# Multilevel attention with the context turned and projected among the scores, and local layers whose first rows are fetched in the stage before

## What was changed

In the multilevel stage the scores are split into near and far ones. The context of tile t - 1 is turned right behind the second turn of the probabilities, its projection stands between the near and the far scores, and ScalarE copies the turned context behind the second turned tile. In the local layers the buffers for the first rows and chunks move out of the stages into `Layer`. The attention stage loads the first two chunks of the gated stage before its last tile; the gated stage loads the first two row tiles of the next attention before its last two chunks (and the `mirror` stage those of the first layer); each loader's stage waits for the transfers to land before it ends.

```diff
@@ -1395,7 +1395,7 @@
                         mm = pe.matmul(to, xs[:, at % 2, w * NEAR:w * NEAR + P], wv[:], start=True, stop=True)
                     mm.then_inc(s_full[bank], 1)
 
-                def scores(t, at):
+                def near_scores(t, at):
 
                     if not (isinstance(t, int) and t == 0):
                         pe.wait_ge(s_sub, t * 5 - 1)
@@ -1410,6 +1410,8 @@
                                 pe.matmul(p_s[h][w * NEAR:(w + 1) * NEAR, group * WIDE:(group + 1) * WIDE],
                                           q[rows, group, here:here + NEAR], k[rows, group, here:here + WIDE],
                                           start=False, stop=(group == GROUPS - 1))
+
+                def far_scores(t, at):
                     if not (isinstance(t, int) and t == 0):
                         pe.wait_ge(s_sub, t * 5)
                     pe.wait_ge(s_kx, t + 1)
@@ -1478,19 +1480,20 @@
                             turn_back(t - 1)
                         turn(b, j, 0)
                         turn(b, j, 1)
+                        if not first(b, j):
+                            turn_context(t - 1)
                         extras(b, "E", j, after2[1], t + 3)
                         if j == 3:
                             cleaned(b, "I7", 2)
                         if j == TB - 1:
                             cleaned(b, "I7", TB - 1)
-                        scores(t + 1, after[1])
+                        near_scores(t + 1, after[1])
+                        if not first(b, j):
+                            out_project(t - 1)
+                        far_scores(t + 1, after[1])
                         turn(b, j, 2)
                         turn(b, j, 3)
-                        if not first(b, j):
-                            turn_context(t - 1)
                         turn(b, j, 4)
-                        if not first(b, j):
-                            out_project(t - 1)
 
                 pe.wait_ge(s_in, INS * 16)
                 for item in range(ITEMS):
@@ -1505,7 +1508,8 @@
                 values(None, "V", 0, 0, 1)
                 cleaned(None, "K", len(CHUNKS) - 1)
                 cleaned(None, "E", 0)
-                scores(0, 0)
+                near_scores(0, 0)
+                far_scores(0, 0)
                 sequences(pe, seq)
                 mix(BATCH - 1, TB - 1)
                 turn_back(NT - 1)
@@ -1581,10 +1585,10 @@
                         exponentials(b, j)
                         keep_turned(b, j, 0)
                         keep_turned(b, j, 1)
+                        if not first(b, j):
+                            keep_context(t - 1)
                         keep_turned(b, j, 2)
                         keep_turned(b, j, 3)
-                        if not first(b, j):
-                            keep_context(t - 1)
                         keep_turned(b, j, 4)
 
                 act.wait_ge(s_in, INS * 16)
@@ -2127,6 +2131,20 @@
         self.gain = sb("gain", [P, 2])
         self.w2 = sb("w2", [P, FT, D])
         self.b2 = sb("b2", [P, D])
+        self.rows = sb("rows", [P, 2, D])
+        self.chunk = sb("chunk", [P, 2, TC, D])
+
+    def load_rows(self, sp, source, t, s, s_done):
+        row = t * P + (t >> 3) + 1
+        sp.dma_start(self.rows[:, s, 0:LOCAL_DH], source[bass.ds(row, P), 0:LOCAL_DH]).then_inc(s_done, 16)
+        sp.dma_start(self.rows[:, s, LOCAL_DH:D], source[bass.ds(row - 1, P), LOCAL_DH:D]).then_inc(s_done, 16)
+
+    def load_chunk(self, sp, source, c, s, s_done):
+        row = c * CH + (c >> 1) + 1
+        sp.dma_start(self.chunk[:, s, :, 0:D // 2],
+                     source[bass.ds(row, CH), 0:D // 2].rearrange("(j p) d -> p j d", p=P)).then_inc(s_done, 16)
+        sp.dma_start(self.chunk[:, s, :, D // 2:D],
+                     source[bass.ds(row - 1, CH), D // 2:D].rearrange("(j p) d -> p j d", p=P)).then_inc(s_done, 16)
 
     def load_attention(self, sp, g, layer, s_done):
         sp.dma_start(self.scales[:], g.dram["L3_ffn_scales"][bass.ds(layer, 1), :, :].rearrange("a k d -> (a k d)")
@@ -2154,7 +2172,8 @@
     with Phase(nc, "mirror") as ph:
         zero = ph.sb("zero", [BATCH, D])
         maskin = ph.sb("maskin", [P, 2, 2 * WINDOW])
-        s_zero, s_st, s_layer, s_rotary, s_scaled, s_kept = (ph.sem(n) for n in ("zero", "st", "layer", "rotary", "scaled", "kept"))
+        s_zero, s_st, s_layer, s_rotary, s_scaled, s_kept, s_rows = (
+            ph.sem(n) for n in ("zero", "st", "layer", "rotary", "scaled", "kept", "rows"))
         with nc.Block() as block:
             @block.gpsimd
             def _(pool):
@@ -2184,6 +2203,9 @@
                 for m in g.mirrors:
                     sp.dma_start(m[0:BATCH * (SEQ + 1)].rearrange("(n s) d -> n s d", s=SEQ + 1)[:, 0, :], zero[:]).then_inc(s_st, 16)
                 sp.wait_ge(s_st, 16 * (BATCH + 2))
+                for t in range(2):
+                    ly.load_rows(sp, g.mirrors[0], t, t, s_rows)
+                sp.wait_ge(s_rows, 64)
                 sp.wait_ge(s_rotary, 32)
                 sp.wait_ge(s_layer, 48)
                 ph.clear_before(sp)
@@ -2193,9 +2215,8 @@
 def local_attention(nc, g, layer):
     source, target = g.mirrors
     ly = g.layer
-    wqkv, wo, mask16, ident16, table, kept = ly.wqkv, ly.wo, ly.mask16, ly.ident16, ly.table, ly.kept
+    wqkv, wo, mask16, ident16, table, kept, slot = ly.wqkv, ly.wo, ly.mask16, ly.ident16, ly.table, ly.kept, ly.rows
     with Phase(nc, "loc") as ph:
-        slot = ph.sb("slot", [P, 2, D])
         sT = ph.sb("sT", [P, 2, P])
         rot = ph.sb("rot", [P, 4, HH, LOCAL_DH])
         part = ph.sb("part", [P, 4, HH, LOCAL_DH])
@@ -2221,7 +2242,7 @@
         p_s = [ph.ps(f"s{i}", [P, CH]) for i in range(2)]
         p_o = [ph.ps(f"o{i}", [P, CH]) for i in range(2)]
         p_x = [ph.ps(f"x{i}", [P, CH]) for i in range(2)]
-        s_layer, s_clear = ph.sem("layer"), ph.sem("clear")
+        s_layer, s_clear, s_chunk = ph.sem("layer"), ph.sem("clear"), ph.sem("chunk")
         s_slot, s_full, s_clean = ph.two("slot"), ph.two("full"), ph.two("clean")
         s_w, s_mul, s_sq, s_vc, s_add = (ph.sem(n) for n in ("w", "mul", "sq", "vc", "add"))
         s_red, s_floor, s_pow, s_kn, s_qn, s_kp = (ph.sem(n) for n in ("red", "floor", "pow", "kn", "qn", "kp"))
@@ -2269,16 +2290,9 @@
         with nc.Block() as block:
             @block.sync
             def _(sp):
-                def load(t, s):
-                    row = first_row(t)
-                    sp.dma_start(slot[:, s, 0:LOCAL_DH], source[bass.ds(row, P), 0:LOCAL_DH])\
-                      .then_inc(s_slot[s], 16)
-                    sp.dma_start(slot[:, s, LOCAL_DH:D], source[bass.ds(row - 1, P), LOCAL_DH:D])\
-                      .then_inc(s_slot[s], 16)
-
                 def next_load(t, s):
                     sp.wait_ge(s_full[1], use(1, "SH", t - 2) + 1)
-                    load(t, s)
+                    ly.load_rows(sp, source, t, s, s_slot[s])
 
                 def own(t, s):
 
@@ -2309,8 +2323,6 @@
                                  g.x_tok[:, bass.ds(t, 1), :].rearrange("p a d -> p (a d)")).then_inc(s_st, 16)
 
                 def prologue():
-                    load(0, 0)
-                    load(1, 1)
                     ly.load_ffn(sp, g, layer, s_layer)
                     next_load(2, 0)
                     next_load(3, 1)
@@ -2328,11 +2340,16 @@
                     if more(t, 2):
                         cross(t + 1, 1 - s)
                         own(t + 2, s)
+                    elif more(t, 1):
+                        sp.wait_ge(s_st, 16 * (2 * CH // P))
+                        for c in range(2):
+                            ly.load_chunk(sp, target, c, c, s_chunk)
 
                 loop(sp, prologue, body)
                 store(NT - 1)
                 sp.wait_ge(s_st, 16 * NT)
                 sp.wait_ge(s_layer, 80)
+                sp.wait_ge(s_chunk, 64)
                 ph.clear_before(sp)
 
             @block.tensor
@@ -2343,7 +2360,8 @@
                         pe.wait_ge(s_clean[b], n)
 
                 def shifted(t, s, k):
-                    pe.wait_ge(s_slot[s], (k + 1) * 32)
+                    if not isinstance(t, int) or t > 1:
+                        pe.wait_ge(s_slot[s], k * 32)
                     fill(1, "SH", t)
                     pe.transpose(p_x[1][:, 0:P], slot[:, s, :], g.ident[:]).then_inc(s_full[1], 1)
 
@@ -2738,9 +2756,8 @@
 def gated_ffn(nc, g, layer):
     target, source = g.mirrors
     ly = g.layer
-    w1, b1, gain, w2, b2 = ly.w1, ly.b1, ly.gain, ly.w2, ly.b2
+    w1, b1, gain, w2, b2, slot = ly.w1, ly.b1, ly.gain, ly.w2, ly.b2, ly.chunk
     with Phase(nc, "gff") as ph:
-        slot = ph.sb("slot", [P, 2, TC, D])
         total = ph.sb("total", [P, 2, TC])
         mean = ph.sb("mean", [P, 2, TC])
         power = ph.sb("power", [P, 2, TC])
@@ -2756,7 +2773,7 @@
         p_g = [ph.ps(f"g{i}", [P, CH]) for i in range(2)]
```

(19 more changed lines are left out.)

## The program it belongs to

```python
def _mla(q, k, v, m, p, L):                # m = 64, p = 8, L = 4, 16 heads of 8
    ...
    Kls.append(_pool(k, s)); Vls.append(_pool(v, s))          # s = m * 2**l // p
    ...
    S = jnp.einsum('bcqd,bckd->bcqk', Qc, Kwin)               # near scores
    ...
    Al = jnp.einsum('bcwd,bcpd->bcwp', q.reshape(bh, nbl, w, d), Kprev)   # far scores, each level
    ...
    maxes = jnp.stack([A.max(axis=-1) for A in As], axis=-1)
    mn = maxes.min(axis=-1, keepdims=True)
    exps = [jnp.exp(A - mn) for A in As]
    ...
    return out                             # sum over levels of the shares times values
return o @ W_proj + b_proj

def shift_tokens(t):
    a, s = jnp.split(t, 2, -1)
    s = jnp.pad(s, ((0, 0), (1, 0), (0, 0)))[:, :-1]
    return jnp.concatenate([a, s], -1)
...
for i in range(DEPTH):                     # DEPTH = 6
    x = attn_layer(shift_tokens(x), Wqkv[i], q_scale[i], k_scale[i], Wo[i]) + x
    x = ffn_layer(shift_tokens(x), ln_g[i], ln_b[i], W1[i], b1[i], W2[i], b2[i]) + x
```

## The kernel as it stood

| | |
|---|---|
| median of three runs | 7226.78 us (7215.28 to 7232.24) |
| the profiled execution's own time | 7226.01 us |
| its span | 7224.2 us |
| TensorE (PE) busy | 6046.1 us, 84% |
| VectorE (DVE) busy | 4906.8 us, 68% |
| ScalarE (ACT) busy | 3472.9 us, 48% |
| GpSimd (POOL) busy | 3044.5 us, 42% |
| mean granted TensorE clock | 0.922 of full |
| multilevel stage, 2309 to 2866 us | PE busy 448.95 us of 557.00, DVE 269.54, ACT 239.10, granted clock 0.88 |

### Its profile

How to read it: one execution, slowest core, us unless ns; L and a number is a source line. 1 busy time by engine, 2 the same in 40 slices (tenths; PEclk the granted TensorE clock), 3 DMA queues, 4 the chain that set the end, 5 groups by cost and what they waited for, 6 DMA issues and landing times. The chain is left out here.

```text
span 7224.2 us, 223906 instructions
## 1 busy us (share of the span) xinstructions
PE 6046.1 (84%) x85514; PEld 4018.9 (56%) x85514; DVE 4906.8 (68%) x8518; ACT 3472.9 (48%) x5724; POOL 3044.5 (42%) x1935
## 2 busy tenths in 40 slices
PE   7999999752997787759987997899699879978995
PEld 4666666531774555536654665566466546655663
DVE  4888888246114545458976896798489768967985
ACT  4888888211333444225543553455355435534552
POOL 0000000000001000138865884788388658847882
PEclk7999999775998987779999999999899999999998
DMA  4000000000000000013322332233233323322332
GB/s 141 18 18 18 18 20 15 15 2 24 0 0 9 2 2 2 6 40 71 74 68 59 73 75 67 62 73 72 60 72 73 76 55 73 73 65 63 75 72 57
DMA packets 383168, 335.62 MB, mean 46 GB/s; under 512 B 175527, under 2 KB 270026, under 8 KB 381642
## 3 DMA queue, kind: packets, MB, share of 16 engines
q1 hardware_dynamic: 382794, 330.40, 18.2%
HBM read 79.26 MB, written 50.34 MB: 18 GB/s over the span
## 5 line engine op out<-in xcount | busy, mean ns | idle before, releaser
L2684 POOL TENSOR_TENSOR loc_rnorm<-loc_floor,minus_half 128x16 f32<-128x16 f32 x384 | 1117.5, 2910 | 278.7 <-DVE loc_floor L2498 257.0
L2358 PE MATMUL loc_p_w<-layer_wqkv,loc_sT 128*128 128x512 f32 x2304 | 1175.1, 619 | 15.7 <-DVE loc_part L2485 15.0
L2676 POOL TENSOR_TENSOR loc_rot<-loc_rot,loc_part 128x512 f32<-128x512 f32 x768 | 969.3, 1282 | 139.9 <-DVE loc_part L2485 139.8
L2483 DVE TENSOR_TENSOR loc_rot<-loc_p_w,layer_table 128x512 f32<-128x512 f32 x768 | 527.0, 686 | 350.1 <-ACT loc_square L2587 306.9
L496 DVE CUSTOM_DVE_ANT_0 att_biased<-att_p_s,time_bias 128x1024 f32<-128x1024 f32 x512 | 625.5, 1222 | 176.0 <-PE att_p_s L428 99.2
L546 ACT ACTIVATE att_probs<-att_biased,att_least 128x1024 f32<-128x1024 f32 x512 | 590.7, 1154 | 179.8 <-DVE att_least L496 170.5
L2587 ACT ACTIVATE loc_square<-loc_p_w 128x512 f32<-128x512 f32 x768 | 436.3, 593 | 494.0 <-PE loc_p_w L2358 493.2
L437 PE MATMUL att_p_t<-ident,att_probs 128*128 128x128 f32 x4096 | 564.7, 275 | 26.7 <-DVE att_pT L504 14.8
L437 PEld LDWEIGHTS att_p_t<-ident,att_probs 128*128 128x128 f32 x4096 | 468.8, 141 | 168.6 <-issue 59.5
L2485 DVE TENSOR_TENSOR loc_part<-loc_p_w,layer_table 128x512 f32<-128x512 f32 x768 | 521.7, 679 | 0.0
L2358 PEld LDWEIGHTS loc_p_w<-layer_wqkv,loc_sT 128*128 128x128 f32 x2304 | 367.0, 193 | 277.2 <-ACT loc_v L2595 121.5
(11 more groups left out here) (412 smaller groups left out, 11987.4 us busy)
## 6 DMA issues: line engine op xcount, KB each, us to landing
loc_vw<-loc_v SPq DMA_DIRECT2D x3060, 64.0 KB, 2.0
loc_slot<-mirror SPq DMA_DIRECT2D x384, 32.0 KB, 1.7
mirror<-x_tok SPq DMA_DIRECT2D x192, 64.0 KB, 1.6
gff_slot<-mirror SPq DMA_DIRECT2D x96, 128.0 KB, 2.4
mirror<-x_tok SPq DMA_DIRECT2D x48, 256.0 KB, 2.3
layer_wqkv<-in_L_ffn_Wqkv SPq DMA_DIRECT2D x7, 1536.0 KB, 8.0
q_terms<-prj_parts SPq DMA_DIRECT2D x24, 384.0 KB, 3.2
att_q<-q_terms SPq DMA_DIRECT2D x64, 144.0 KB
```

The costliest lines, as they stand in the source:

```text
L2358: pe.matmul(p_w[n % 2][:], sT[:, s, :], wqkv[:, m * CH:(m + 1) * CH], start=True, stop=True).then_inc(s_w, 1)
L2483: dve.tensor_tensor(rot[:, m], x, cos.to_broadcast([P, HH, LOCAL_DH]), ALU.mult)
L2676: pool.tensor_tensor(rot[:, m], rot[:, m], part[:, m], ALU.add).then_inc(s_add, 1)
L2684: pool.tensor_tensor(rnorm[:, half], floor_[:, half], g.minus_half[:, 0:LOCAL_HEADS], ALU.pow).then_inc(s_pow, 1)
```

## Forecast, written ahead of the run

Waits at local-stage starts were the main term: 2 (multilevel) + 28 (gated starts) + 17 (attention starts) = 47 us off 7226.8, trimmed a little for late engines, gave 7182 us, between 7163 and 7206.

## On the chip

Run time went down by 1.2%.

With the change the kernel takes 7143.19 us, median of four runs (7135.5 to 7145.01), against 7227.86 us before (7215.28 to 7232.24): the ratio is 0.9884, with a 95% interval from 0.9867 to 0.9901. It is 85 us faster, where 45 us had been forecast. The profiled execution is the fastest of the four, 7135.5 us.

The account below looks back on a forecast made before the run.

Parts of the forecast that it names:

- The local layers: Main term: rows and chunks fetched ahead take 28 us off gated-stage starts and 17 us off attention starts.
- starts of the gated feed-forward: Local layers: VectorE starts just behind the boundary with its chunk already in SBUF; 4.6 us, six times, 28 us.
- the starts of attention: Local layers: first transposed rows no longer keep ScalarE waiting; 3.1 us five times, some 2 us in first layer, 17 us.
- the mis-sized term: Multilevel stage, 32 tiles: about 0.2 us lost per tile, 0.3 to 1.5 won in one of four; 2 us off.
- the win in the tiles without projections: Multilevel stage, two of eight tiles: exponentials stop waiting for VectorE; 1.51 us in one, less in the other.
- the loss: Multilevel tiles: moved projection puts 0.90 us ahead on PE, mixing starts 0.71 us earlier; about 0.2 us lost each.

## Afterwards

### Why the prediction was wrong

The change turns the context of the multilevel attention earlier, projects it between the near and the far scores, and fetches the first rows of each local stage during the stage before. The kernel went from 7227.86 to 7143.19 us; forecast were 7182 us with a range from 7163 to 7206, so the direction was right and the gain of 85 us almost twice the forecast one.

**The local layers came as forecast.** The forecast took 4.6 us off at each of six starts of the gated feed-forward, 28 us, since the first chunk would already be in SBUF. Measured between the last attention result and the first square, the sum went from 49.8 to 24.0 us: 25.8 us. For the starts of attention it took 3.1 us five times and 2 us in the first layer, 17 us, since ScalarE's table had been loaded 3.08 us before rows arrived. Measured were 15.7 us over five, and about 1.6 us in the first. With this part alone the kernel took 7175.82 us, 45 us less than before (ratio 0.9936, 0.9917 to 0.9954). Mechanism and size were both right here.

**The multilevel stage was the mis-sized term: 2 us forecast, 43 us measured** between two profiled executions. The forecast said that the stage loses 0.2 us in each tile and wins 0.3 to 1.5 us in the two of eight tiles without projections. It failed in two places.

The larger one is that the sum held TensorE's clock fixed. The times it was made from had been taken at either level of the clock, and the stage's mean of 0.88 was known, but nothing asked what the change would do to it.

The smaller one is the win in the tiles without projections. The forecast gave the full 1.5 us to one of two, because in the other the exponentials were taken to wait less for VectorE. In the trace of before they waited 1.24 to 1.78 us in seven of these eight tiles and 0.34 us in one only; three of the eight:

```profile
2488.39 2.77 ACT L1550 ACTIVATE mla_probs<-mla_diff 128x1024 f32<-128x1024 f32 x3 [1.50 <-DVE mla_diff L1657]
2504.85 2.77 ACT L1550 ACTIVATE mla_probs<-mla_diff 128x1024 f32<-128x1024 f32 x3 [1.50 <-DVE mla_diff L1657]
...
2633.28 2.77 ACT L1550 ACTIVATE mla_probs<-mla_diff 128x1024 f32<-128x1024 f32 x3 [0.34 <-DVE mla_diff L1657]
```

How long such a tile takes at the full clock in the old order shows in a kernel in which TensorE turned the identity while it waited: five of its eight tiles kept the full clock and took 14.9 to 15.1 us, with the wait of 1.51 us on ScalarE still there. In the new order they take 13.3 to 13.4 us, 1.5 to 1.8 us less in every one. A tile with three projections took 16.24 to 16.30 us before and 16.33 to 16.49 after, one with two 15.19 and 15.31, so the loss was about 0.1 us rather than 0.2. By these rows the order alone is worth some 11 us at the full clock (an estimate: 8 times 1.75 less 23 times 0.12).

**The main cause of the extra gain is TensorE's granted clock, which the forecast held fixed.** From the first to the last mixed tile, the same 7841 matmuls were busy 439.4 us before and 400.0 after, 39.4 of the 43.4 us that this stretch lost. The time at 1.2 GHz fell from 130 to 41 us, the mean granted clock rose from 0.88 to 0.96. Time without TensorE busy fell only from 104.2 to 100.2 us; but at 1.2 GHz the matmuls fill part of the waits, so by the estimate above some 11 of the 43 us belong to the order and some 32 to the clock.

What TensorE did before a fall is in the trace: in one tile without projections it sat idle for 2.32 us waiting for exponentials, did eight turns, waited 1.10 us more, and then ran for 3.4 us at half the clock. With the result added earlier, VectorE's maxima and with them the exponentials come earlier, that wait is 0.7 to 0.8 us, and those tiles keep the full clock in all four sequences. These eight tiles together went from 134.4 to 106.5 us, 28 of the 43 us.

The page "TensorE: Matmul & The Clock Gate" of the Trainium skill says in its section "A second HAM failure mode: psum-queue depth-cycling" that short idle spells between groups of matmuls can make the clock swing between half and full rate, and that throughput then suffers though the median matmul is at full rate. This case's trace agrees: the median matmul of the query and key projections takes 0.59 us, as its shortest does, while 130 of the stretch's 544 us were at the lower clock.

**In these eight tiles it holds in every execution.** Four kernels were profiled in which TensorE idles there for the exponentials as before or longer: the one before, the one with the local part alone, the one with the context turned early but projected late, and the one with the wait put back. In 30 of their 32 such tiles the wait was 2.0 to 2.8 us, and in each of the 30 the clock fell, in the wait's last microsecond or so or within 2.6 us behind it. In the other two it was 1.1 to 1.2 us, and the clock held. With the new order it was 0.7 to 0.8 us in all 16 tiles of two executions, and none fell. The other 23 tiles are another matter: they took 409.2 us before and 393.7 after, but 392.8 with the local part alone, whose multilevel code is that of before. So the remaining 15 us of the 43 can't be put down to the change by these executions; they may be luck of the one before. What is safe in the stage is the 28 us of the eight tiles, about half of it the shorter wait and half the clock (8 times 1.75 us is 14). The times of whole kernels say that the new order in this stage gains 56 us (ratio 0.9923, 0.9906 to 0.9939), so little of its gain can be luck, but part of those 56 us lies outside the eight tiles and isn't traced to a cause.

**Filling or lengthening the wait moves the clock.** With the old order kept and TensorE turning the identity while it waits, the kernel took 7176.43 us against 7221.22 (ratio 0.9941, 0.9925 to 0.9958), the stretch 513.4 us instead of 543.6, at a clock of 0.97, although the 16.2 us of waits for VectorE's result were all still there. The other way round, with the new order in this stage alone the kernel took 7165.51 us; with 24 spare copies of 0.6 us on ScalarE ahead of the exponentials of the eight tiles without projections it took 7216.59, which is level with before. Of the 26.2 us that the stretch lost by that in the profiled executions, 14.6 were the delay and 11.6 were the same matmuls at a lower clock. The eight tiles themselves took 143.0 us instead of 106.5, more than twice the delay, since 51 us of them were now at 1.2 GHz; the other tiles happened to have less of it in that execution. With both the new order and the spare turns the stretch took 504.4 us against 506.8 with the new order: the time at the low clock fell from 55 to 17 us, but TensorE's waits for its own issue grew by 11 us, so how far the two gains are the same stays open.

**Which part of the reordering does it.** With the context turned early but projected at the end of the tile the kernel took 7210.4 us, a gain of 11 us where the whole reordering gave 56; TensorE's wait was still 2.31 us. So most of it hangs on the projection's place, which frees VectorE to take the maxima as soon as the far scores are there.

**What stays open.** The local layers of kernels that didn't touch them took 3949.9, 3936.3, 3956.6, 3958.3 and 3917.4 us in their profiled executions, against 3950.9 before. The two lowest belong to the kernels with spare turns on TensorE in the multilevel stage, hundreds of microseconds earlier. No run told why. The clock is the lesser part of it: the attention tiles of the six layers took 3022.1 us with the spare turns alone against 3037.6 before, with TensorE busy only 3.8 us less, and 3001.9 us with spare turns and new order against 3038.5 with the new order alone, with 9.5 us less busy; the rest is less waiting. As these executions show it, differences of whole kernels carry up to some 30 us that don't come from the stage that was edited, and part of the 45 us of the spare turns and of the 51 us of the copies is of that kind. In the tiles with projections TensorE waits about 1.3 us for the exponentials before and after, and the clock falls behind some and not behind others; what decides there is not settled.

### What to carry to other kernels

When TensorE's mean clock in a stage is visibly below full, split the stage's time into busy and not busy and look for the wait that stands ahead of each fall: shortening that wait can be worth more than its own length (here, some 15 us of delay put back cost the eight tiles that it fell on 36.5 us, and the whole stretch 26.2). Slow matmuls hide waits, so busy time alone overstates what the clock costs; a run in which the clock stays up shows the waits at their true length. Profile the unchanged stage twice before a difference of ten or twenty microseconds is put down to an edit. A reordering that adds a little to each tile (0.1 us here) can still pay when it takes out the longest idle spell of a period. When a forecast takes one tile for typical, look at the others of its kind first: the wait that was taken to be smaller in every second tile was so in one of eight. Spare matmuls in the wait are a cheap test of whether the clock is at stake, since they move nothing that the result needs; what they gain can be lost again in waits for issue (23.8 to 35.0 us here, on top of the new order).

### What the runs showed of the hardware

A wait of 2.3 us, eight matmuls in 1.1 us and another wait of 1.1 us came before a stretch at 1.2 GHz, in a stage where TensorE was busy 81% of the time (439.4 of 543.6 us). Several stretches followed each other in places, 17.1 us at the longest. In the tiles without projections the clock fell in or just behind each of 30 waits of 2.0 to 2.8 us and behind none of 18 waits of 0.7 to 1.2 us, as long as no spare turns stood in them; with spare turns and 1.0 to 1.3 us of idle time left, three of eight fell. Behind the boundary of a local stage the engines don't come together: in the attention stage GpSimd started at 3831.75, and ScalarE and TensorE at 3835.02 and 3835.06, 3.3 us later, although the rows were there and the trace names no releaser for either ("issue"). Before the change GpSimd and ScalarE came 2.75 us apart at that place (3886.42 and 3889.17). That bounds what more prefetching can bring there.
